# New order at the beginning and end of a 16-batch attention and FP4 feed-forward kernel, with 70 unused TensorE products at its start

**Profiler page.** The page is one execution under the profiler, slowest core; times in us unless marked ns, Lnnn a source line. Parts: engine busy times, 40 slices in busy tenths (PEclk is TensorE's granted clock), DMA queues, the critical chain, the costliest instruction groups (busy, mean ns, idle before and its releaser), DMA issues. The chain is left out here.

```text
span 1309.7 us, 19079 instructions
## 1 busy us (share of the span) xinstructions
PE 1262.4 (96%) x5969; PEld 558.6 (43%) x5969; DVE 1104.3 (84%) x1862; ACT 1000.4 (76%) x1766; POOL 779.5 (60%) x1098
## 2 busy tenths in 40 slices
PE   1999999999999999999999999999999999999995
PEld 0344444444444444444444444444444444444442
DVE  6687888979889798888979889897988979888786
ACT  4896777868778687877868777786877868777785
POOL 3342856748476573856748476574847648475563
PEclk9999999999999999999999999999999999999998
DMA  9424142240524314142240434315152341424212
GB/s 208 82 55 101 41 131 48 55 115 19 129 47 95 83 28 129 37 129 48 64 113 19 120 48 110 68 37 128 29 129 47 76 102 27 113 47 104 47 47 81
DMA packets 227858, 102.63 MB, mean 78 GB/s; under 512 B 202015, under 2 KB 202538, under 8 KB 227758
## 3 DMA queue, kind: packets, MB, share of 16 engines
q1 hardware_dynamic: 224158, 100.34, 33.3%
q10 hardware_dynamic: 3600, 1.08, 0.5%
HBM read 36.24 MB, written 16.78 MB: 40 GB/s over the span
## 5 line engine op out<-in xcount | busy, mean ns | idle before, releaser
L466 PE MATMUL ring<-x,w_all 128*128 128x512 f16 x2816 | 736.6, 381 | 11.0 <-DMA x<-x_parts 5.9
L1478 DVE TENSOR_SCALAR ring<-ring,ratio 128x512 f32<-128x512 f32 x516 | 387.4, 754 | 111.0 <-PE ring L466 101.4
L970 ACT ACTIVATE ring<-ring,ratio 128x512 f32<-128x512 f32 x528 | 347.3, 660 | 91.1 <-PE ring L466 84.8
L466 PEld LDWEIGHTS ring<-x,w_all 128*128 128x128 f16 x2816 | 260.4, 98 | 361.5 <-ACT ring L970 48.7
L1001 ACT ACTIVATE y<-y,ratio_d 128x512 f32<-128x512 f32 x480 | 304.2, 662 | 31.9 <-PE y L489 31.1
L1903 POOL CAST h_hi<-h 128x512 f16<-128x512 f32 x175 | 118.6, 678 | 272.0 <-DVE h L1501 272.0
L488 PE MATMUL y<-h_hi,w_all 128*128 128x512 f16 x704 | 266.8, 379 | 0.5 <-DVE h_lo L1611 0.5
L489 PE MATMUL y<-h_lo,w_all 128*128 128x512 f16 x704 | 266.8, 379 | 0.0
L1905 POOL TENSOR_TENSOR h_lo<-h,h_hi 128x512 f16<-128x512 f32 x175 | 225.1, 1286 | 14.0
L553 PE MATMUL aux<-wo,x 128*128 128x512 f16 x768 | 186.2, 379 | 0.0
L1487 DVE SCALAR_TENSOR_TENSOR th<-th,ring 128x512 f32<-128x512 f32 x176 | 119.8, 681 | 37.3 <-ACT th L990 37.3
(11 more groups left out here) (136 smaller groups left out, 1294.8 us busy)
## 6 DMA issues: line engine op xcount, KB each, us to landing
xn<-in_L_attn_x_dram SPq DMA_DIRECT2D x16, 1024.0 KB, 5.9
out_dram<-fin SPq DMA_DIRECT2D x64, 256.0 KB, 2.4
fin<-in_L_attn_x_dram SPq DMA_DIRECT2D x60, 256.0 KB, 3.0
xn<-in_L_attn_x_dram SPq DMA_DIRECT2D x4, 256.0 KB, 3.4
att<-in_L_attn_Wo_dram SPq DMA_DIRECT2D x1, 1024.0 KB, 8.7
x<-x_parts SPq DMA_TRANSPOSE x64, 3.2
pt<-p_parts SPq DMA_TRANSPOSE x64, 2.8
y_turn<-y_planes SPq DMA_TRANSPOSE x60, 3.1
```

Source lines behind the costliest of these rows:

```text
L466: last = nc.tensor.matmul(bank[:, :], w_all[:, column, k, :], x16[:, parity, part, k % KT, :], start=(k % KT == 0 and part == 0), stop=(pa ...
L970: nc.scalar.activation(bank[:, :], bank[:, :], ACT.Copy, scale=ratio[:, G % STEPS, k:k + 1])\
L1478: nc.vector.tensor_scalar(bank[:, :], bank[:, :], ratio[:, n, k:k + 1], None, ALU.mult)\
```

**Old kernel.**

| what | value |
|---|---|
| median of three runs | 1310.63 us |
| the profiled execution | 1311.55 us, span 1309.7 us |
| TensorE (PE) busy | 1262.4 us, 96% |
| VectorE (DVE) busy | 1104.3 us, 84% |
| ScalarE (ACT) busy | 1000.4 us, 76% |
| GpSimd (POOL) busy | 779.5 us, 60% |
| TensorE busy from 0 to 31 us | 2.64 us |
| TensorE busy from 140 to 300 us | 160.00 us of 160 |
| TensorE busy from 1285 to 1297 us | 9.68 us of 12 |
| TensorE busy from 1297 us to the end | 0 of 12.7 us |

**Reference program.**

```python
# x: (16, 512, 512) f32; rank 64; inner width 1408; FP4 weights, groups of 128
xn = layernorm(x)                                   # over the last axis, eps 1e-5
# attention
q = (xn @ Ws) @ (xn @ Wa).T / 8                     # causal, softmax over j
s = softmax(causal(q)) @ xn @ Wo.T + bo
# feed-forward, weights unpacked from 4-bit codes and scaled per group
gate, up = split(xn @ dequant(gate_up_packed).T)    # 1408 each
y = (silu(gate) * up) @ dequant(down_packed).T
g = silu(y / sqrt(mean(y * y) + 1e-6))
out = x + s * g
```

**Patch.** The first iteration's lists are new on all engines, and so are the lists of the part after the last batch. The lists of the steady iterations are kept. In the first iteration:

- ScalarE centers x (`center`: the mean less x), and the negative reciprocal deviation is folded into the factors of `x_high` and `x_low`. VectorE's `norm` is gone there.
- The factor VALUE moves from `scale_values` into the scales; `scale_values` is gone.
- The packed words are loaded with the first column on ScalarE's queue and the rest on SyncE's queue. Ws and Wa are loaded later by ScalarE, Wo and the bias later by SyncE, behind the turns of x.
- The four turns of x stand ahead of the first turn of a weight column.
- `busy_work(n)` issues n products of 128x128 by 128x512 into `y[0]`, whose results are not used: 56 ahead of `scale_top`, and 14 in groups of 1 to 3 between the gate and up products that follow.

After the last batch, `rms_pair` computes the RMS factors for two tiles at a time, all squares stand ahead of the tanh calls, and VectorE does all four last additions.

```diff
+            def busy_work(n):
+                for _ in range(n):
+                    nc.tensor.matmul(y[0][:, :], ident16[:, :], a_lo[:, :], start=True, stop=True)
...
                 if is_first(b):
+                    busy_work(56)
                     scale_top()
+                    gate(0, 0)
+                    busy_work(2)
+                    gate(0, 1)
+                    up(0, 0)
+                    busy_work(1)
+                    gate(0, 2)
+                    up(0, 1)
+                    busy_work(1)
+                    gate(0, 3)
                     scale_spread()
+                    gate(1, 0)
+                    busy_work(2)
+                    up(0, 2)
                     weight_sums()
...
+                    busy_work(3)
+                    up(0, 3)
+                    busy_work(3)
+                    up(1, 0)
                     gate(1, 1)
...
+                    busy_work(2)
                     gate(1, 2)
...
+            def center(t):
+                act.wait_ge(aggr_done, t + 1)
+                nc.scalar.activation(in_lanes(xq[:, t, :]), by_lanes(xn[:, t, :]), ACT.Identity, bias=mv[:, t, 0:1],
+                                     scale=-1.0).then_inc(xn_done, 1)
...
+                if is_first(B):
+                    act.wait_ge(rstd_done, t + 1)
+                    factor = minus_rstd[:, t:t + 1]
+                else:
+                    factor = XSCALE
+                nc.scalar.activation(x_parts[:, t, 0, :], xq[:, t, :], ACT.Copy, scale=factor).then_inc(xhi_done, 1)
-
-            def scale_values(c):
-
-                p = (c + 1) // 2
-                act.wait_ge(value_ready, p + 1)
-                own = values[:, p % 2, c - chunks(p)[0], :]
-                nc.scalar.activation(own, own, ACT.Copy, scale=VALUE).then_inc(value_scaled, 1)
...
                 if is_first(b):
-                    turn_w(0)
                     turn_x(0, 0)
-                    load_next()
                     turn_x(0, 1)
                     turn_x(0, 2)
                     turn_x(0, 3)
+                    turn_w(0)
+                    load_wo()
                     turn_w(1)
+                    turn_w(4)
+                    turn_w(3)
                     turn_w(2)
+                    load_next()
...
                 if not work:
                     gate(-1, 3)
                     up(-1, 2)
-                    up(-1, 3)
                     down(-2, 0)
                     down(-2, 1)
+                    up(-1, 3)
...
+                def rms_pair(j):
+
+                    k = 4 * (b - 1) + 2 * j
+                    c = slice(2 * j, 2 * j + 2)
+                    pool.wait_ge(sq_done, k + 2)
...
```

More of the change, by code:

```diff
@@ L151, in gated_attention_ffn, with words_at @@
                      for n in range(2))
+        gu_words = gu_packed.rearrange("(t w q) d -> q w t d", w=32, q=4)
+        d_words = down_packed.rearrange("(t p) w -> p t w", p=P)
+        def words_at(q, lo, hi, t):
+            return words[32 * q:32 * q + 32, lo:hi, t * KT:(t + 1) * KT, :].rearrange("p c g w -> p c (g w)")
         x16_1 = x16[:, 1, :, :, :].rearrange("p a b c -> p (a b c)")
@@ L259, in _, with load_wo @@
                 sp.dma_start(xn[:, t, :], x_v[0][:, t, :]).then_inc(x_first[t], 16)
-            for n, w in enumerate((Ws, Wa)):
+            for t in range(2):
                 for q in range(4):
[L262 to L265, removed]
+                    sp.dma_start(words_at(q, 1, STEPS, t), gu_words[q][:, t * STEPS + 1:(t + 1) * STEPS, :]).then_inc(d_gu, 16)
+            sp.dma_start(raw_words[:, :, 16:DWORDS], d_words[:, :, 16:DWORDS]).then_inc(d_down, 16)
+            def load_wo():
+                sp.dma_start(att[:, :, :], Wo.rearrange("(t p) h -> p t h", p=P)).then_inc(d_wo, 16)
+                sp.dma_start(bias[:, :], bo.partition_broadcast(P)).then_inc(d_bo, 16)
             def iteration(b, par, work, prev, more):
@@ L279, in store @@
                 def store(t):
-                    if not work and t >= 2:
-                        sp.wait_ge(add_last, t - 1)
+                    if not work:
+                        sp.wait_ge(add_last, t + 1)
                     else:
@@ L368, in iteration @@
                     turn_x(b + 1, 3)
+                    turn_w(10)
                     return
@@ L612, in iteration @@
                     down(0, 1)
+                    aux_half(0, 0)
+                    up(1, 1)
+                    down(0, 2)
+                    aux_half(0, 1)
+                    up(1, 2)
+                    gate(1, 3)
                     up(1, 3)
                     up(2, 0)
-                    down(0, 2)
                     gate(2, 1)
+                    down(0, 3)
+                    gate(3, 0)
+                    up(2, 1)
+                    gate(2, 2)
                     aux_half(1, 0)
                     aux_half(1, 1)
-                    gate(2, 2)
-                    up(2, 1)
-                    down(0, 3)
+                    down(1, 0)
+                    down(1, 1)
+                    gate(3, 1)
                     gate(2, 3)
@@ L624, in iteration @@
                     aux_half(2, 1)
[L625 to L630, removed]
                     down(1, 2)
                     down(1, 3)
+                    up(3, 0)
+                    gate(3, 2)
+                    aux_half(3, 0)
+                    up(2, 2)
+                    up(3, 1)
+                    gate(3, 3)
                     up(2, 3)
-                    gate(3, 1)
                     aux_half(4, 0)
                     aux_half(4, 1)
-                    gate(3, 2)
+                    up(3, 2)
+                    up(4, 0)
                     gate(4, 0)
+                    up(3, 3)
                     down(2, 0)
-                    gate(3, 3)
+                    gate(4, 1)
                     aux_half(5, 0)
-                    gate(4, 1)
-                    up(3, 1)
+                    gate(5, 0)
                     down(2, 1)
+                    gate(4, 2)
                     down(2, 2)
[L646 to L657, removed]
                     down(2, 3)
                     down(3, 0)
+                    up(4, 1)
+                    gate(4, 3)
+                    gate(5, 1)
+                    aux_half(6, 0)
+                    up(4, 2)
+                    up(5, 0)
+                    aux_half(6, 1)
                     gate(5, 2)
+                    down(3, 1)
                     up(4, 3)
-                    down(3, 1)
                     up(5, 1)
@@ L665, in iteration @@
                     aux_half(7, 0)
+                    aux_half(7, 1)
                     gate(6, 0)
-                    aux_half(7, 1)
                     down(3, 2)
+                    down(3, 3)
                     up(5, 2)
+                    up(6, 0)
                     gate(6, 1)
                     aux_half(8, 0)
-                    down(3, 3)
                     down(4, 0)
-                    up(6, 0)
+                    down(4, 1)
+                    down(4, 2)
+                    up(6, 1)
@@ L675, in iteration @@
+                    gate(6, 2)
                     up(5, 3)
-                    down(4, 1)
-                    gate(6, 2)
                     aux_half(9, 0)
-                    aux_half(9, 1)
-                    up(6, 1)
+                    up(6, 2)
                     gate(6, 3)
                     gate(7, 0)
-                    aux_half(10, 0)
[L684 to L688, removed]
@@ L689, in iteration @@
-                    up(7, 0)
+                    down(4, 3)
+                    aux_half(9, 1)
+                    down(5, 0)
+                    gate(7, 1)
+                    up(6, 3)
+                    up(7, 0)
+                    down(5, 1)
+                    aux_half(10, 0)
                     gate(7, 2)
-                    down(5, 1)
+                    up(7, 1)
+                    gate(8, 0)
                     down(5, 2)
-                    up(7, 1)
                     gate(7, 3)
-                    up(6, 3)
+                    up(7, 2)
@@ L696, in iteration @@
                     aux_half(11, 0)
                     aux_half(11, 1)
-                    up(7, 2)
+                    gate(8, 1)
+                    up(7, 3)
                     up(8, 0)
-                    gate(8, 0)
                     down(5, 3)
-                    up(7, 3)
+                    gate(8, 2)
+                    gate(9, 0)
                     down(6, 0)
                     up(8, 1)
-                    down(6, 1)
-                    gate(8, 1)
-                    down(6, 2)
@@ L708, in iteration @@
[L708 to L713, removed]
                     gate(8, 3)
                     gate(9, 1)
+                    down(6, 1)
+                    up(8, 2)
+                    aux_half(12, 0)
+                    aux_half(12, 1)
                     up(8, 3)
-                    aux_half(12, 1)
```

(239 more changed lines are left out.)

177 lines of the change are left out of this document (54 added, 123 removed).

**Effect.** Run time went down by 0.57%.

The changed kernel takes 1303.12 us (median of four runs, 1302.36 to 1303.41) against 1310.56 us (median of four, 1309.8 to 1311.1): a ratio of 0.9943, 95% interval 0.9927 to 0.9959, or 7.4 us less. (A fourth run of the kernel before brings its median from 1310.63 to 1310.56 us.) The forecast was 1296 us with a range from 1290 to 1303; the measured time lies 0.1 us above that range.

What follows compares the result with a forecast made beforehand. TensorE was taken as full through most of the run, so only the stretch before it fills and the final drain could move. 11.5 + 2 - 2 + 2.5 + 0.5 = 14.5 us off 1310.6 gave 1296 us, range 1290 to 1303.

Steps and rivals of the forecast that it cites:

- The first gate product 11.5 us earlier, at 19.5 us: Kernel start: first weight column issued at about 16.5 us, landing about 3 us later, releases TensorE 11.5 us earlier.
- Clock and gaps give 2 us, late columns and the 14 products take 2 us: First iteration: 2 us gained by sparing the cold stretch and gaps, 2 us lost to column arrivals and 0.2 us fillers.
- The 56 products end as the first gate is released: Kernel start: unused products fill TensorE from about 4.6 us for 14 to 18 us, sparing real products the cold clock.
- 3 us from the end: After the last batch: paired scales and VectorE additions save 2.5 us, down products ahead of the last up product 0.5.
- The strongest way to the other side: Kernel start: fillers at low clock take 24 us, columns then arrive late behind the Wo load, 1314 us; slower given 0.03.

**Why the direction and the place of the gain were right and its size was wrong.**

**The main cause, shown.** The gain comes from the earlier start of the first gate product. The change put it at 21.1 us in place of 31.1, and the kernel went from 1310.56 to 1303.12 us. With the low halves of two x tiles alone put back behind the unpacking of weights, the first gate product started at 27.75 us, 6.6 us later, and the kernel took 1310.38 us, 7.3 us more, although all other parts of the change were in. The start isn't all, though: 27.75 us is still 3.3 us ahead of the 31.09 us before the change, and the time was no better than before. From the first gate product to VectorE's first output in the steady iterations (the first steady output, below) the new beginning takes 2.1 us more than the old one, and 2.8 us more in the kernel with the two late halves. The rest of the gain: the old end put back alone gave 1304.73 us (the new one is worth 1.6 us), and all unused products taken out gave 1304.22 us (they are worth 1.1 us).

**The first gate product 11.5 us earlier, at 19.5 us.** It came 9.95 us earlier, at 21.14. The chain was right: statistics ahead of all, x turned by 17 us, then the weight column, issued at 16.79 us where 16.5 was forecast. Mis-sized was its landing, put at 3 us: it took 4.35, among the other loads. This term was 1.5 us too large.

**Clock and gaps give 2 us, late columns and the 14 products take 2 us, so nothing is lost behind the first product.** This step failed. 9.95 us of lead became 7.8 us by the first steady output, 2.1 us less. The term that was mis-sized is the second: it was about 4 us and not 2.

The traces, one of each kernel, can be counted out for this. The table goes from the first gate product to the 450th useful product of 512 columns behind it, which lies in the second iteration, where the lists are the same again. At the full spacing of 0.216 us these take 97.1 us in every kernel. The other columns say where the rest went: into products 0.43 us apart (low clock), into unused products, into small products (of scales and scores), and into idle time, which is what is left. The split between low clock and idle is an estimate, good to about a microsecond, as the ends of products are modelled.

| kernel | first gate product at | from it to the 450th | low clock | unused products | small products | idle |
|---|---|---|---|---|---|---|
| before | 31.1 us | 108.3 us | 2.7 | 0 | 1.4 | 7.1 |
| changed | 21.1 us | 110.4 us | 1.0 | 3.4 | 1.9 | 7.0 |
| changed, less all 70 unused | 20.7 us | 113.1 us | 5.8 | 0 | 2.4 | 7.8 |
| changed, less the 14 in the gaps | 21.2 us | 110.6 us | 3.9 | 0 | 2.1 | 7.5 |
| changed, less the 56 at the front | 21.0 us | 111.1 us | 0.6 | 3.4 | 1.9 | 8.1 |

The clock gave 1.7 us (1.0 in place of 2.7), near the 2 us forecast. The 14 products took 3.4 us: they were put at 0.2 us each only where a gap was short, as if most of them lay in time that was lost anyway, but idle time didn't shrink, and they held TensorE for nearly all their length. The scale products, which came ahead of the first gate product before and stand behind it now, took another 0.5 us. Idle time is the same as before (7.0 against 7.1 us), so waits for late columns and scaled banks lost nothing on balance: behind the first gate product TensorE waited 0.65 us for a weight column, 2.5 us for ScalarE and 0.7 us for VectorE, where before it was 0.2, 1.0 and 2.2 us.

Leaving the 14 out would not have mended it: without them the kernel took 1302.55 us, the same within the noise, as the low clock then cost 3.9 us in place of 1.0. With no unused products at all the low clock cost 5.8 us and the first steady output came 2.2 us later, 138.1 us in place of 135.9. On balance either group alone did most of what both did. Whether the 7.0 us of idle time could be less isn't shown: with Wo's scaling moved from ScalarE to VectorE a wait of 1.6 us for ScalarE went, one of 1.2 us for VectorE came, and the time stayed at 1302.86 us.

**The 56 products end as the first gate is released.** They took 13.9 us and ended at 18.5 us, 2.7 us ahead of it. The granted clock fell all the same: it is 0.60 from 21 to 24 us. The changed kernel less these 56 took 1303.34 us, the same. In the Trainium skill, "TensorE: Matmul & The Clock Gate", section "What's actually happening", an idle TensorE goes back to half clock and sustained activity releases it; this trace agrees in that the clock fell behind pauses of 0.6 and 1.8 us around a single small product.

**3 us from the end.** It was 1.6 us. The paired scales and the additions on VectorE gave 2.0 us, not 2.5, and the down products placed ahead of the last up product took 0.4 us where they were to give 0.5. With the old end the last transposes ended at 1289.93 us, with the new one at 1290.31.

**The steady iterations keep their lists and so their time.** They gave back 0.7 us (the lead was 7.8 us at 136 us and 7.1 us at 1275), with one wait of 0.5 us for VectorE between 400 and 500 us that the kernel before doesn't have. In the traces this goes with the unused products: from the first to the last steady output it is 1132.7 us in the kernel before and in the three kernels with the 56, the 14 or all 70 left out, and 1133.3 to 1133.6 us in the four that have all 70, each of which shows such a wait between 400 and 600 us. Each kernel was traced once, and why products in the first 33 us should do this isn't shown. By the traces it takes 0.8 us off what the unused products are worth, 2.2 us at the first steady output; between the medians 1.1 us are left.

**The strongest way to the other side, a low clock through all 56 products that holds the first gate to 29 us.** It didn't happen: their first eight ran at the low clock, 0.43 us apart, and the other 48 at about 0.22. The 1314 us of this case were not added up from terms; a first gate product at 29 us would still have come 2 us earlier than before.

The sum, by the two traces: 14.5 forecast, less 1.5 (landing), 2.1 (behind the first product), 1.4 (end) and 0.7 (steady) is 8.8, beside 8.7 between the spans. A further microsecond is the profiled execution of before, which took 1311.55 us where the median is 1310.56.

**What to carry to other kernels.**

When a stretch is bound by arrivals, ask first which single chain releases the first product, and shorten that: two calls of 0.7 us on VectorE, put on the wrong side of an unpacking, decided 7.3 us of 1303. Then count what the engine does behind its new start, by kind: low clock, filler, small products, idle. Put filler into the sum at its full length, as the 14 products here cost 3.4 us and left idle time where it was; they paid for themselves by the clock, and no more. Where two groups of filler serve one end, leave out each alone as well as both: either group alone gave nearly all that both gave, and leaving both out cost 1.1 us.

**What the runs showed of the hardware that wasn't expected.**

The column of the granted clock can read 1.00 while products run at half speed. Without the unused products, the stretch from 24 to 27 us of the kernel reads:

```profile
24.00:27.00 3.00, 3.00 (x7) 0.41 (x6) 1.05 (x3) 2.22 (x6) 0.00 (x0) 1.00 1.60 96
```

Seven products in 3 us are 0.43 us apart, where 0.22 is the full speed. With the 56 products at the front a fall is recorded (0.60 from 21 to 24 us); without them, at the same spacing, none is. The spacing is the safer reading. In the Trainium skill, "TensorE: Matmul & The Clock Gate", section "Wait — 56ns, not 53.3ns?", products of 512 columns are 426.7 ns apart cold and 215.7 ns warm; both spacings are seen here.

With the scaling of Wo moved to VectorE, the first scaling of a 128x512 f32 tile from and to SBUF, begun 0.14 us ahead of a GpSimd instruction, took 0.66 us; the three that met one under way took 1.59 us. GpSimd's instruction was slower too, 1.55 us where it took 1.16 in the changed kernel. In the Trainium skill, "SBUF — State Buffer", section "🔬 SBUF: two separate sides", VectorE in a two-port mode and GpSimd hold a shared port pair exclusively, each for a whole instruction; the durations in step with GpSimd's agree. That these scalings ran in such a mode no run here shows.
